# Refined attention: values two steps later behind a tile's last transposes, the next tile's queries and scores two steps later behind the last scores

### Which function is being tuned?

```python
scores = jnp.einsum('bhid,bhjd->bhij', q, k) * scale
kerple = -p * jnp.log1p(a * dist[None])
attn_t = jnp.transpose(scores, (0, 2, 3, 1))
kerple_t = jnp.broadcast_to(jnp.transpose(kerple, (1, 2, 0))[None], attn_t.shape)
combined = jnp.concatenate([attn_t, kerple_t], axis=-1)      # 2H values of each pair of tokens
hdn = jax.nn.gelu(jnp.dot(combined, w1) + b1, approximate=False)
refined = jnp.transpose(jnp.dot(hdn, w2) + b2, (0, 3, 1, 2))
scores = jnp.where(causal[None, None], scores + kerple[None] + refined, -jnp.inf)
weights = jax.nn.softmax(scores, axis=-1)
out = jnp.einsum('bhij,bhjd->bhid', weights, v)
return jnp.dot(out.transpose(0, 2, 1, 3).reshape(Bx, Lx, H * D), w_o)
```

### What does the change do?

Three constants of the schedule. The first entry of the next tile may come 7 steps instead of 5 behind the last entry laid; the products with the values of a tile start two steps later behind its last transposes, and with them the output projection and all that is counted from it (the next tile's transposes, the opening of the tile after it); the spreading of the queries is placed one step instead of three ahead of the tile's first score entry. The work of each engine is the same, in another order.

```diff
     def open_entries(k):
 
-        if entry and entry == entry0[k + 1] and entry < J and len(steps) < entry_step[-1] + 5:
+        if entry and entry == entry0[k + 1] and entry < J and len(steps) < entry_step[-1] + 7:
             return entry
         return entry0[min(k + 2, NT)] if k < 1 or len(steps) > o_at[k - 1] else entry0[k + 1]
...
-        blocks = [(begin + jb // 3, k, jb) for jb in range(length[k] // P)]
+        blocks = [(begin + 2 + jb // 3, k, jb) for jb in range(length[k] // P)]
         value_blocks += blocks
         o_at.append(blocks[-1][0])
         y_at.append(o_at[-1] + 1)
...
-    spread_at = {max(entry_step[entry0[k]] - 3, entry_step[entry0[k] - 1] + 1): k for k in range(1, NT)}
+    spread_at = {max(entry_step[entry0[k]] - 1, entry_step[entry0[k] - 1] + 1): k for k in range(1, NT)}
```

### What did one profiled run look like?

The page is one execution under the profiler, slowest core; times in us unless marked ns, Lnnn a source line. Parts: engine busy times, 40 slices in busy tenths (PEclk is TensorE's granted clock), DMA queues, the critical chain, the costliest instruction groups (busy, mean ns, idle before and its releaser), DMA issues. The chain is left out here.

```text
span 2752.5 us, 33889 instructions
## 1 busy us (share of the span) xinstructions
PE 2348.9 (85%) x11509; PEld 1125.3 (41%) x11509; DVE 1745.6 (63%) x3310; ACT 1292.1 (47%) x2028; POOL 548.5 (20%) x727
## 2 busy tenths in 40 slices
PE   5999989999779478988888798878989787896998
PEld 3433344333357233444443435424344443435433
DVE  5677766777632557756647364557847566484798
ACT  3654546554333235654725446426746547164221
POOL 0000000000042433322314032423413223141000
PEclk9999999999879689999999899989989999998999
DMA  3000000000261223212131120232112120211443
GB/s 98 18 1 1 1 0 0 1 0 1 54 194 52 63 88 85 70 31 66 36 86 44 38 82 1 72 96 66 51 50 69 52 75 17 75 44 60 91 97 77
DMA packets 134955, 144.79 MB, mean 53 GB/s; under 512 B 28624, under 2 KB 106096, under 8 KB 132336
## 3 DMA queue, kind: packets, MB, share of 16 engines
q1 hardware_dynamic: 132752, 138.59, 18.5%
q0 software_dynamic: 2048, 4.20, 0.5%
HBM read 50.85 MB, written 20.59 MB: 26 GB/s over the span
## 5 line engine op out<-in xcount | busy, mean ns | idle before, releaser
L1541 ACT ACTIVATE work<-work 128x1024 f32<-128x1024 f32 (+24 forms) x304 | 281.2, 932 | 507.6 <-DVE work L1626 506.5
L1626 DVE TENSOR_TENSOR work<-ps,hid_tab 128x512 f32<-128x512 f32 (+30 forms) x768 | 352.7, 510 | 204.4 <-PE ps L1472 202.1
L1586 POOL TENSOR_TENSOR arena<-arena,score_tab 128x512 f32<-128x512 f32 (+27 forms) x384 | 361.5, 943 | 585.0 <-PE ps L1472 585.0
L1472 PE MATMUL ps<-arena,kron 64*128 64x512 f32 (+24 forms) x1216 | 321.3, 609 | 113.8 <-DMA arena<-xT 72.4
L569 ACT ACTIVATE ca_p<-ca_s,exp_shift 128x1024 f32<-128x1024 f32 x256 | 271.5, 1111 | 251.3 <-PE ca_s L512 251.3
L1482 PE MATMUL ps<-work,kron 128*64 128x512 f32 (+24 forms) x1216 | 304.2, 578 | 42.6 <-DVE mx L1636 32.6
L1458 PE MATMUL ps<-kT,qs 128*128 128x512 f32 (+7 forms) x768 | 300.8, 519 | 8.7 <-DVE stage L1606 4.7
L581 DVE TENSOR_TENSOR ca_acc<-ca_acc,ca_p 128x1024 f32<-128x1024 f32 x192 | 233.2, 1214 | 72.2 <-ACT ca_p L569 65.3
L512 PE MATMUL ca_s<-qT,kT 64*128 64x512 f32 x1024 | 259.3, 626 | 3.6 <-PEq L66 3.6
L523 PE MATMUL ca_o<-ca_p,V 128*64 128x512 f32 x1024 | 247.5, 605 | 0.0
L1497 PE MATMUL ps<-ident,arena 128*128 128x128 f32 x1152 | 205.0, 304 | 35.4 <-ACT arena L1553 21.5
(11 more groups left out here) (257 smaller groups left out, 2998.7 us busy)
## 6 DMA issues: line engine op xcount, KB each, us to landing
arena<-stage SPq DMA_DIRECT2D x80, 256.0 KB, 3.4
arena<-xT SPq DMA_DIRECT2D x80, 256.0 KB, 3.5
wb<-expert_weights SPq DMA_DIRECT2D x32, 512.0 KB, 6.4
queries<-arena SPq DMA_DIRECT2D x16, 512.0 KB, 3.5
stage<-queries SPq DMA_DIRECT2D x14, 512.0 KB, 4.2
arena<-stage SPq DMA_DIRECT2D x16, 224.0 KB, 3.1
arena<-xT SPq DMA_DIRECT2D x16, 224.0 KB, 3.2
second_weights<-second SPq DMA_DIRECT2D x1, 3472.0 KB, 15.3
```

The source lines that it names most:

```text
L1472: last = nc.tensor.matmul(hp(m, a)[:, 0:groups * w].rearrange("p (g w) -> p g w", g=groups), kron1[half, :], F(n)[half, :, :], start=True, ...
L1541: nc.scalar.activation(h2, h2, ACT.Gelu).then_inc(gelu_made, 1)
L1586: last = nc.gpsimd.tensor_tensor(f, f, score_tab[:, start:start + w], op=ALU.add)
L1626: last = nc.vector.tensor_tensor(hs(n)[:, a * BANK + i * w:a * BANK + i * w + w], hp(m, a)[:, i * w:i * w + w], hid_tab[:, start:start + w ...
```

### What were the times without the change?

| | |
|---|---|
| median of 3 runs | 2750.27 us |
| profiled execution | 2754.36 us, span 2752.5 us |
| busy PE / DVE / ACT / POOL | 2348.9 / 1745.6 / 1292.1 / 548.5 us |
| refined attention, first batch (scores, hidden layer and so on) | from about 1000 to 1720 us |
| refined attention, second batch | from about 1830 to 2515 us |

### What did the forecast say?

The prediction took the two attention stages to be bound by TensorE and the order of its stream. Its terms, 16 + 8 - 7 = 17 us less, gave 2733 us, range 2713 to 2754.

### What happened to the run time?

Faster: a run takes 1.5% less time than it did.

| | before | after |
|---|---|---|
| median | 2752.97 us (6 runs) | 2713.19 us (6 runs) |
| ratio, 95% interval | | 0.985 (0.9835 to 0.9864) |
| span of the profiled execution | 2752.5 us | 2713.2 us |

The change saved 39.8 us, 1.5%. I had forecast 17 us. The same 33889 instructions ran, so the saving is in waiting and in the clock. These lines are of the page of after (busy time of each engine, then line, operation, tiles, busy and mean ns, idle before and its releaser); they answer to the earlier trace rows.

What follows compares the result with a forecast made beforehand.

Steps and rivals of the forecast that it cites:

- the size of this term: Spreading of the queries: about 16 us saved, three quarters of VectorE's 22.1 us in 6 waits for the queries' DMA.
- The discount to three quarters: Spreading of the queries: only three quarters of VectorE's 22.1 us wait counted as saved, about 16 us.
- The forecast's four steps of cover: Spreading: two more steps before the scores and the spreading two steps nearer to them cover a wait with other work.
- The values: Products with the values: half of TensorE's 16.3 us wait for ScalarE's copies of the last transposes goes, 8 us saved.
- The cost against it: Next tile's later entries: fewer units left before the first unit that reads them, exposing arena DMAs, 7 us lost.
- The strongest way to the other side: Lost lead exposes 3 us more arena DMA at each of 14 tile starts, 42 against 24 us gained, ending at 2768 us.

### Why the forecast had the right direction and less than half the size

**The main cause.** The change saved 39.8 us, and 35 us of it come with two of its three shifts: the next tile's entries two steps further behind the last ones, and the spreading of the queries two steps nearer to the scores. With these two alone, and the values as before, the kernel took 2718.6 us, a ratio of 0.9871 (0.9844 to 0.9898). They take VectorE's detour out of TensorE's way. Before, VectorE met the spreading (the wait for the fetch, then two copies of together 1.4 to 2.4 us) right behind the last scores, and TensorE's next hidden layer stood behind it. TensorE's wait for VectorE before the hidden layer fell from 41.3 to 6.1 us. The 29.5 us of it that stood right behind a spreading, in eight waits, went whole, and 5.3 us came back at the scores. The Trainium skill, in "PSUM — Partial Sum Buffer", section "Engine vs sequencer instructions", says that VectorE's queue is strictly first in, first out; the trace agrees: a wait of 5.16 us for the fetch held up the table additions behind it, and through them TensorE for 6.34 us.

**The step that failed: the size of this term.** The forecast took three quarters of VectorE's own wait for the queries' fetch (22.1 us in 6 waits), 16 us. But TensorE is what bounds these stages, so its own idle time counts: 29.5 us behind the spreadings went, 5.3 us came back at the scores, and some 6 us of short waits for VectorE away from any spreading went too. Together that is 30 us in place of 16. The discount to three quarters doesn't fit the trace: behind the six spreadings that waited for the fetch, TensorE stood 24.4 us, more than VectorE's own 22.1 us. And the forecast had nothing for the copies. With the fetch made early in one batch and the order left alone, that batch had no fetch wait at all, and TensorE still stood 5.5 us of 14.6 us behind the spreadings; at two seams it had stood 2.56 and 2.57 us behind copies with no fetch wait. The two shifts take that away too.

**Both shifts are needed for all of it, and the forecast counted both.** The spreading moved alone saved 11 us: TensorE's wait of 41.3 us fell to 9.9 us, but 22.9 us stood up at the scores. The entries moved alone saved 23 us and left 17.5 us. With both moved, 5.9 and 5.3 us were left. The forecast's four steps of cover are there: the spreading went from two to six steps behind the last scores. What it left out is the other side: the spreading came from three steps to one ahead of the scores that read it, and with four and one steps 22.9 us stood up there, with six and one 5.3 us.

**The values.** The forecast gave 8 us, half of the 16.3 us that TensorE stood before them. It read one stall of 5.23 us there; each batch has one. With all three shifts this wait fell by 5.4 us. Moved alone the values saved 26 us (ratio 0.99, 0.9871 to 0.993), and the wait fell to 3.9 us. But the terms don't add. On top of the other two shifts the medians give the values 5 us (2718.6 to 2713.2 us), the two attentions in the traces 1 us, and the intervals overlap; on top of the entries' shift alone they give nothing (2728.6 and 2729.1 us). So that this term came near its 8 us is not shown. Alone, they made the two attentions 24.3 us shorter, of which 15.6 us are idle time of TensorE (12.4 us before the values, 3.6 us before the hidden layer) and 8.6 us are matmuls that ran faster. How much of these 8.6 us the shift would bring again is open, as said below.

**The cost against it.** The forecast took 7 us for a shorter lead of the arena's DMAs. TensorE's wait for them was 72.4 us before and 70.7 us after: that loss did not come in the changed kernel (with entries and spread alone it was 76.4 us, 4 us more). Another came that was not forecast: the second layer's wait for VectorE's maxima rose by 8.9 us, from 32.6 to 41.5 us. A loss of about the forecast's size came, but by another wait, so that the sum has it nearly right is luck. The strongest way to the other side, 42 us more of arena waits, had nothing to it.

**The sum again.** In the two attentions TensorE's idle time fell by 29 us: 30 us from the spreading, 5.4 us before the values and 1.7 us at the arena's DMAs, against 8.9 us at the maxima and small changes elsewhere. Another 5.6 us are matmuls that ran faster, which the forecast put at nothing. The other 5 us of the 39.8 us lie outside the changed code in the two traces.

**What a stall costs beyond itself.** After the 6.34 us of standing, four hidden-layer matmuls of 448 columns took 1.86 us, where four of 456 columns took 1.03 us some five microseconds later. The granted clock in three stretches from that stall on, in the kernel before (length, PE busy, PEld, DVE, ACT, POOL, PEclk) shows why:

```profile
1040.00:1045.00 5.00, 0.00 (x0) 0.00 (x0) 2.25 (x4) 0.00 (x0) 0.00 (x0) 0.66 0.35 84
1045.00:1049.00 4.00, 3.69 (x7) 1.53 (x8) 2.96 (x7) 2.45 (x3) 1.24 (x2) 0.57 0.00 0
1049.00:1053.00 4.00, 3.85 (x15) 1.02 (x14) 3.12 (x6) 0.53 (x2) 1.25 (x2) 1.00 0.16 34
```

The clock was at its lower level, 1.2 GHz, for most of the stretch after the stall (0.57) and at 2.4 GHz in the next. In the changed kernel it stayed at 1.00 through this place. The Trainium skill, "TensorE: Matmul & The Clock Gate", Part 1 on the clock gate, has an idle TensorE at 1.2 GHz and a busy one at 2.4 GHz; the rows agree (0.66 and 0.57 in the two stretches with and behind the stall, 1.00 in the busy one after them). The forecast left this out. PE's busy time in the two attentions fell by 5.6 us, from 1214.4 to 1208.8 us; with the values alone moved it fell by 8.6 us, and with the spreading alone it rose by 2.8 us. The same schedule differs by about 5 us between the two batches of one trace (609.7 and 604.7 us), so how much of this belongs to the change is not shown. Nor is a long stall needed for it: in the changed kernel with the spreading put back, the values of the second tile took 7.11 us after only 1.78 us of standing, as they took 7.49 us after 5.23 us in the kernel before and 5.4 us in the changed one.

**What stays open.** Why the parts overlap by 21 us is accounted for only at the second tile's values, where TensorE stood 5.2 us in each batch and either shift alone removes the stall: 10.5 us, with the slower matmuls behind it (7.49 against 5.4 us) some 14 us. The other 7 us are inside the intervals of the ratios. Moving the entries also brought 4 us of standing before the fourth tile's values in each batch, where there was 0.5 us. This and the loss at the maxima were not tried by themselves.

### What carries over to other kernels?

Size a removed stall by the idle time of the engine that bounds the stage, at the first instruction behind the stall, and not by the wait of the engine that caused it; here they were 29.5 and 22.1 us. When a wait is to be covered by moving an instruction in an in-order stream, look at both sides: how far it stands behind its input, and how far ahead of who reads it. Here the shift towards the reader alone moved much of the stall to the reader (22.9 us there), and only with two more steps of other work ahead of it did both waits become short. And when two shifts each lengthen the distance between the same stages, don't add their gains: list the stalls that each removes, and count each stall once.

### What did the hardware show that was not expected?

After 5.23 us of standing, the 96 matmuls of the second tile's values took 7.49 us at a mean granted clock of 0.72, so in part at 1.2 GHz; without it they took 5.4 us at a granted clock of 1.00. But in another order of the same work they took 7.11 us after only 1.78 us of standing, at a mean granted clock of 0.76, with TensorE busy for 4.94 us of a stretch of 5 us shortly ahead, at a granted clock of 1.00 (2.4 GHz). Between kernels that are the same up to that point, the start of the first scores varied from 996 to 1003 us, so differences of a few microseconds between two single traces say nothing outside the changed code.
